# Wide attention: the value products of two pairs of heads in one block, in one bank, with one copy

## The chip, the cores and the metric

The kernel runs on one core of a Trainium2 chip. The metric is the device time of one execution in microseconds (us). The kernel before takes 1451.68 us (median of three runs, 1447.32 to 1453.41).

## The reference

The program is four layers on x of shape (8, 256, 128): each adds a gated attention with a context of the same shape, then a gated feed-forward. The change touches only the attention of layer 1, called wide attention here:

```python
xn = layernorm(x)                                    # gamma and beta are applied by the stage before
q = (xn @ w_q).reshape(B, SQ, 16, 64)                # 16 heads of 64 features, INNER = 1024
k, v = split(context @ w_kv)                         # likewise
scores = einsum('bqhd,bhkd->bhqk', q * 64**-0.5, k)  # 256 x 256 for each head
attn = softmax(scores)
out = einsum('bhqk,bkhd->bqhd', attn, v).reshape(B, SQ, 1024)
x = x + tanh(g_xattn[1]) * tanh(gate) * (out @ w_out + b_out)
```

All of it is computed in fp32 accuracy. Projections and scores run as fp32r products of a high and a low part, and the value product is a plain fp32 matmul.

## The kernel before

The stage walks over M = 64 steps m. A step is a pair of heads of one batch: b = m // 8 is the batch and p = m % 8 the pair. Each step has two halves, s = 0 and s = 1, one for each head; n = 2m + s counts heads. The five engines run the same loop, each with its own instruction list written out by hand, and meet only at semaphores. There is no planner: the order in each list is the order in the code.

**TensorE** in one step (lines 2759 to 2776): for s = 0 the scores of head n (`scores`, lines 2708 and 2709, four matmuls of 256 columns into one of two score banks), the query and key projection of step m+3 (`project`, lines 2672 to 2674, six matmuls into the one bank QKB), the turning of the probabilities of head n-3 (`turn`, line 2718, four transposes into one of two banks TRS), and the value product of step m-3 (`pv`, line 2731, four matmuls, each of which shows as two records). For s = 1 come the scores and the turning again. In steps with p = 3 to 6 a quarter of the next batch's value projection follows (`project_v`). After the step with p = 4, from m = 12 on, comes the output projection of the batch before (`out`, line 2741), and after p = 7, from m = 15 on, two transposes for the layer norm (`turn_ln`).

The value product writes one head's 64 output features to partitions 0 to 63 of the bank OB and the other head's to partitions 64 to 127. Its weights have 64 columns, where every other matmul of the stage has 128. It uses only columns 0 to 255 of the bank.

**ScalarE** (lines 2824 to 2856): for s = 0 the high part of the projection of step m+3 (`split`, line 2784), the exponentials of head n (line 2839, two of them, each with a read of its accumulated sum), and the copy of the value product of step m-3 out of OB (line 2847). For s = 1 it copies the turned probabilities of the odd head n-4 (line 2834) and then does the exponentials. In steps with p = 3 to 6 it copies a quarter of the projected values (`copy_v`, line 2790) at the end.

**VectorE** (lines 2929 to 2971): in each half the maximum of the scores of head n (line 2934), then reciprocal and scaling for head n-1 (lines 2904 and 2941); for s = 0 also the copy of the turned even head n-4 (line 2947) and the low part of the projection (line 2899). After `out` it adds to the residual and takes the statistics of the layer norm. **GpSimd** scales the other half of each head's probabilities (line 2886).

The semaphores that matter here: `scores(n)` waits for the exponentials of head n-2 (`p_ready`, line 2703), because there are two score banks. `project` waits for both parts of the projection before (line 2684). `turn(n)` waits for both scalings of head n and for the copy of head n-2 out of its bank. `pv(m)` waits for the copies of both turned heads, for the copy of the last product out of OB, and for the projected values. There are four buffers `pt` for turned heads.

Of the kernel before, what the change touches and what calls it, by code (L numbers as in the profile page):

```python
# [23 lines left out]
P = 128  # L24
B, S, D = 8, 256, 128
# [2565 lines left out]
def wide_attention(c, w, gate, next_loads):  # L2591
# [21 lines left out]
    bias_scaled, biased = sem("bias_scaled"), sem("residual_biased")  # L2613
    wh_ready, wl_ready, th_ready, tl_ready = (sem(n) for n in ("weights_high", "weights_low", "tokens_high", "tokens_low"))

    AHEAD, SLOTS = 3, 4
    KL, KH, Q = range(3)
    stacked = [sem(f"stacked{i}") for i in range(SLOTS)]
    in_slot = lambda m: (stacked[m % SLOTS], 64 * (m // SLOTS + 1))
# [1 line left out]
    with ExitStack() as own:  # L2621
# [7 lines left out]
        sm = sb("sm", [P, 4, TPB])  # L2629
        rs = sb("rs", [P, 4, TPB])  # L2630
        pn = sb("pn", [P, 4, TPB, S])
        pt = sb("pt", [P, 4, TPB, S])
        vv = sb("vv", [P, 2, TPB, H * W64])
        oT = sb("oT", [P, 2, NP, S])
        g2 = sb("g2", [P, 1])
# [7 lines left out]
        with nc.Block() as block:  # L2643
# [24 lines left out]
            @block.tensor  # L2668
            def _(pe):
                def split_product(o, left, right):  # L2670

                    pe.matmul(o, left[0], right[0], start=True, stop=False)
                    pe.matmul(o, left[0], right[1], start=False, stop=False)
                    return pe.matmul(o, left[1], right[0], start=False, stop=True)

                def wait_split(b, chunks):
                    pe.wait_ge(wh_ready, chunks)
                    pe.wait_ge(wl_ready, chunks)
                    pe.wait_ge(th_ready, 2 * (b + 1))
                    pe.wait_ge(tl_ready, 2 * (b + 1))  # L2680

                def project(m):
                    b, p = divmod(m, NP)
                    need(pe, lo_ready, m)
                    wait_split(b, 2 if p < NP // 2 and b == 0 else len(CHUNKS))
                    part = lambda k: [x[:, p * P:(p + 1) * P] for x in split_w[k]]
                    split_product(QKB[:, 0:S], part("Wk"), [x[:, b % 2, 1, :] for x in tok])
                    split_product(QKB[:, S:2 * S], part("Wq"), [x[:, b % 2, 0, :] for x in tok]).then_inc(qk_ready, 1)

                def project_v(b, i):  # L2690
                    t, half = divmod(i, 2)
                    need(pe, v_ready, 4 * b + i)
                    wait_split(b, 4)
                    split_product(VB[:, :], [x[:, b % 2, 1, t * P:(t + 1) * P] for x in tok],
                                  [x[:, half * 512:(half + 1) * 512] for x in split_w["Wv"]]).then_inc(vp_ready, 1)

                def scores(n):
                    m, s = divmod(n, 2)
                    if s == 0:
                        pe.wait_ge(*in_slot(m))  # L2700
                        if m == 0:
                            pe.wait_ge(zeroed, 1)
                    need(pe, p_ready, 2 * (n - 1))
                    for t in range(TPB):
                        o = NPS[n % 2][:, t * S:(t + 1) * S]
                        q = slice(t * P, (t + 1) * P)
                        both = stack[:, m % SLOTS, s, :, :]
                        pe.matmul(o, both[:, Q, q], both[:, KH, :], start=True, stop=False)
                        i = pe.matmul(o, both[:, Q, q], both[:, KL, :], start=False, stop=True)  # L2709
                    i.then_inc(n_ready, 1)  # L2710

                def turn(n):
                    pe.wait_ge(norm0_ready, n + 1)
                    pe.wait_ge(norm1_ready, n + 1)
                    need(pe, (pt_even, pt_odd)[n % 2], n // 2)
                    for k in range(TPB):
                        for t in range(TPB):
                            i = pe.transpose(TRS[n % 2][:, k * S + t * P:k * S + (t + 1) * P],  # L2718
                                             pn[:, n % 4, t, k * P:(k + 1) * P], c.ident[:])
                    i.then_inc(tr_ready, 1)  # L2720

                def pv(m):
                    b, p = divmod(m, NP)
                    pe.wait_ge(pt_even, m + 1)
                    pe.wait_ge(pt_odd, m + 1)
                    need(pe, o_ready, m)
                    pe.wait_ge(v_ready, 4 * (b + 1))
                    for k in range(TPB):
                        for s in range(2):
                            h = 2 * p + s  # L2730
                            i = pe.matmul(OB[W64 * s:W64 * (s + 1), 0:S], vv[:, b % 2, k, h * W64:(h + 1) * W64],
                                          pt[:, (2 * m + s) % 4, k, :], start=(k == 0), stop=(k == 1))
                    i.then_inc(pv_ready, 1)

                def out(b):
                    pe.wait_ge(o_ready, NP * (b + 1))
                    need(pe, xnT_ready, b)
                    for t in range(TPB):
                        o = MISC[:, t * D:(t + 1) * D]
                        for p in range(NP):  # L2740
                            i = pe.matmul(o, oT[:, b % 2, p, t * P:(t + 1) * P], w["Wo"][:, p * D:(p + 1) * D],
                                          start=(p == 0), stop=(p == NP - 1))
                    i.then_inc(po_ready, 1)

                def turn_ln(b):
                    pe.wait_ge(xn_ready, 2 * (b + 1))
                    for t in range(TPB):
                        i = pe.transpose(MISC[:, t * P:(t + 1) * P], xn[:, t, :], c.ident[:])
                    i.then_inc(xT_ready, 1)

                for s, all_loads in w["loaded"]:
                    pe.wait_ge(s, all_loads)
                project(0)
                project(1)
                project_v(0, 0)
                project(2)
                for i in range(1, 4):
                    project_v(0, i)
                for m in range(M + 8):
                    b, p = divmod(m, NP)  # L2760
                    for s in range(2):
                        n = 2 * m + s
                        if m < M:
                            scores(n)
                        if s == 0 and m + AHEAD < M:
                            project(m + AHEAD)
                        if 0 <= n - 3 < 2 * M:
                            turn(n - 3)
                        if s == 0 and 0 <= m - 3 < M:
                            pv(m - 3)  # L2770
                    if 3 <= p < 7 and b + 1 < B:
                        project_v(b + 1, p - 3)
                    if m >= 12 and (m - 12) % NP == 0 and (m - 12) // NP < B:
                        out((m - 12) // NP)
                    if m >= 15 and (m - 15) % NP == 0 and (m - 15) // NP < B:
                        turn_ln((m - 15) // NP)

            @block.scalar
            def _(act):
# [6 lines left out]
                def copy_v(b, i):  # L2786
                    t, half = divmod(i, 2)
                    act.wait_ge(vp_ready, 4 * b + i + 1)
                    need(act, pv_ready, NP * (b - 1))
                    act.copy(vv[:, b % 2, t, half * 512:(half + 1) * 512], VB[:, :]).then_inc(v_ready, 1)  # L2790

                for s, all_loads in w["loaded"]:
# [31 lines left out]
                for m in range(M + 8):  # L2824
                    b, p = divmod(m, NP)
                    for s in range(2):
# [3 lines left out]
                        if s == 1 and 0 <= n - 4 < 2 * M:  # L2830
                            k = n - 4
                            act.wait_ge(tr_ready, k + 1)
                            need(act, pv_ready, k // 2 - 1)
                            act.copy(pt[:, k % 4].rearrange("p t n -> p (t n)"), TRS[k % 2][:, :]).then_inc(pt_odd, 1)
                        if m < M:
                            act.wait_ge(max_ready, n + 1)
                            need(act, tr_ready, n - 3)
                            for t in range(TPB):
                                act.activation(pn[:, n % 4, t, :], NPS[n % 2][:, t * S:(t + 1) * S], ACT.Exp,  # L2839
                                               bias=nm[:, n % 4, t:t + 1],  # L2840
                                               accum_out=sm[:, n % 4, t:t + 1]).then_inc(p_ready, 1)
                        if s == 0 and 0 <= m - 3 < M:
                            k = m - 3
                            act.wait_ge(pv_ready, k + 1)
                            if k % NP == 0:
                                need(act, po_ready, k // NP - 1)
                            act.copy(oT[:, k // NP % 2, k % NP, :], OB[:, 0:S]).then_inc(o_ready, 1)
                    if p == 1 and b + 1 < B:
                        token_high(b + 1)
                    if 3 <= p < 7 and b + 1 < B:  # L2850
# [45 lines left out]
            def _(v):  # L2896
# [32 lines left out]
                for m in range(M + 8):  # L2929
                    for s in range(2):  # L2930
# [12 lines left out]
                        if s == 0 and 0 <= n - 4 < 2 * M:  # L2943
                            k = n - 4
                            v.wait_ge(tr_ready, k + 1)
                            need(v, pv_ready, k // 2 - 1)
                            v.tensor_copy(pt[:, k % 4].rearrange("p t n -> p (t n)"), TRS[k % 2][:, :]).then_inc(pt_even, 1)  # L2947
                        if s == 0 and m + AHEAD < M:
                            split(m + AHEAD)
                    if m >= 12 and (m - 12) % NP == 0 and (m - 12) // NP < B:  # L2950
# [248 lines left out]
```

## Time and profile before

| | |
|---|---|
| median of the runs | 1451.68 us |
| the profiled execution's own time | 1446.22 us |
| its span, first to last instruction | 1444.5 us |
| TensorE busy | 1232.8 us, 85% of the span |
| VectorE busy | 969.3 us, 67% |
| ScalarE busy | 749.8 us, 52% |
| GpSimd busy | 590.6 us, 41% |
| first and last value product (line 2731) | 405.6 us and 684.1 us after the span's start |

A busy share over the whole span says little here, because the program has eight stages with different limits. What counts is the stage that holds these value products. PE is TensorE's matmuls and PEld its weight loads; DVE is VectorE, ACT is ScalarE, POOL is GpSimd. A row of the timeline gives the start, the duration, the engine, the line, the operation, what is written and read, and how many instructions are merged in it. Matmuls overlap in the array, so the distance between two starts tells more than a duration.

### The profile page before, as it was taken

The page shows a single profiled execution, that of the slowest core. Times are in us where ns is not written, and L with a number is a line of the kernel's source. Part 1 is how long each engine was busy: PE and PEld are TensorE (multiplying, and loading weights), DVE is VectorE, ACT ScalarE, POOL GpSimd, SP SyncE. Part 2 cuts the span into 40 slices and gives each one's busy share as a digit, 9 for nine tenths or more (in the row PEclk, how much of TensorE's full clock was granted, in tenths as well). Part 3 has the DMA queues.
Part 4 walks back from the last instruction along what each step waited for, and adds up shares of the span by engine and source line. Part 5 has one row for each costly group of instructions (what it writes and reads, how often), then busy time and mean ns, then how long its engine had stood idle before and what let it go on. Part 6 is the DMA issues. An engine that isn't in the chain of part 4 may idle for free. (4 is left out here: it accounts for less than half of the span.)

```text
span 1444.5 us, 28538 instructions
## 1 busy us (share of the span) xinstructions
PE 1232.8 (85%) x8948; PEld 1006.2 (70%) x8948; DVE 969.3 (67%) x3043; ACT 749.8 (52%) x1777; POOL 590.6 (41%) x993
## 2 busy tenths in 40 slices
PE   3799968999499999999777888965948999789998
PEld 2677745799388888887665666744936777568886
DVE  5788744356487777776456787843348887687776
ACT  1366634110388777776422454642314556468886
POOL 7377820011155555555452011116055778522122
PEclk9999969899799999999886999966968999799999
DMA  3644163000276655653606643202136631042110
GB/s 71 106 78 58 21 213 111 0 2 1 72 190 153 149 148 144 150 145 88 125 7 86 104 73 48 32 10 47 33 71 121 112 53 27 6 85 67 52 44 15
DMA packets 105387, 112.47 MB, mean 78 GB/s; under 512 B 12937, under 2 KB 84873, under 8 KB 105241
## 3 DMA queue, kind: packets, MB, share of 16 engines
q1 hardware_dynamic: 103481, 107.05, 35.0%
q0 software_dynamic: 1760, 3.61, 1.3%
q8 instruction: 75, 1.23, 0.4%
q14 instruction: 71, 0.58, 0.2%
HBM read 31.42 MB, written 12.58 MB: 30 GB/s over the span
## 5 line engine op out<-in xcount | busy, mean ns | idle before, releaser
L2886 POOL TENSOR_SCALAR L_pn<-L_pn,L_rs 128x256 f32<-128x256 f32 x128 | 138.5, 1082 | 137.8 <-DVE L_rs L2904 134.2
L485 ACT ACTIVATE L_pt<-bank 128x384 f32<-128x384 f32 x256 | 122.5, 492 | 71.4 <-PE bank L355 69.8
L2839 ACT ACTIVATE L_pn<-bank,L_nm 128x256 f32<-128x256 f32 x256 | 119.9, 477 | 33.8 <-DVE L_nm L2934 33.1
L589 POOL TENSOR_SCALAR_AFFINE_SELECT L_pt<-L_pt 128x254 f32<-128x254 f32 x256 | 105.5, 412 | 75.5 <-ACT L_pt L485 73.8
L344 PE MATMUL bank<-L_k_stack,L_q_stack 128*128 128x192 f32 x512 | 122.9, 329 | 9.2 <-DVE L_mx L654 9.2
L2228 DVE TENSOR_TENSOR F_hl<-F_hs,F_hh 128x512 fp32r<-128x512 f32 x128 | 102.2, 824 | 35.9 <-ACT F_hh L2164 35.7
L2934 DVE TENSOR_REDUCE L_nm<-bank 128x2 f32<-128x512 f32 x128 | 87.9, 686 | 28.6 <-PE bank L2709 28.6
L1262 DVE TENSOR_REDUCE L_mx<-bank 128x2 f32<-128x512 f32 x128 | 85.3, 681 | 31.8 <-PE bank L962 31.1
L595 POOL TENSOR_SCALAR_AFFINE_SELECT L_pt<-L_pt 128x254 f32<-128x254 f32 x256 | 105.6, 413 | 0.0
L355 PE MATMUL bank<-L_q_stack,L_k_stack 128*128 128x192 f32 x512 | 99.5, 279 | 2.5 <-DMA L_q_stack<-L_sh 2.3
L344 PEld LDWEIGHTS bank<-L_k_stack,L_q_stack 128*128 128x128 f32 x512 | 90.9, 208 | 14.7 <-DVE L_mx L654 12.7
L2202 POOL TENSOR_TENSOR F_sums<-F_sums 128x512 f32<-128x512 f32 x28 | 38.8, 1384 | 143.3 <-DVE F_sums L2242 143.3
L1116 ACT ACTIVATE L_pt<-bank 128x512 f32<-128x512 f32 x128 | 74.7, 600 | 39.0 <-PE bank L972 37.5
L658 DVE TENSOR_REDUCE L_mx<-bank 128x2 f32<-128x384 f32 x128 | 70.5, 550 | 36.3 <-PE bank L344 35.2
L2161 ACT ACTIVATE F_hs<-bank 128x512 f32<-128x512 f32 x128 | 76.1, 594 | 23.1 <-PE bank L2102 22.0
L1542 PEld LDWEIGHTS bank<-place_first,F_ht 128*128 128x128 f32 x768 | 87.4, 193 | 0.6
L1542 PE MATMUL bank<-place_first,F_ht 128*128 128x128 f32 x768 | 87.6, 276 | 0.0
L2164 ACT CAST F_hh<-F_hs 128x512 fp32r<-128x512 f32 x128 | 79.5, 621 | 13.3 <-PE bank L2115 2.5
L654 DVE CUSTOM_DVE_ANT_0 L_banded_scores<-bank,window_mask 128x192 bf16<-128x192 f32 x256 | 79.7, 348 | 7.6 <-PE bank L344 6.8
L962 PE MATMUL bank<-L_k_stack,L_q_stack 128*128 128x256 f32 x256 | 66.5, 349 | 20.5 <-DVE L_mx L1262 15.3
L355 PEld LDWEIGHTS bank<-L_q_stack,L_k_stack 128*128 128x128 f32 x512 | 77.5, 193 | 6.4 <-ACT L_pt L485 3.6
L2718 PE MATMUL bank<-ident,L_pn 128*128 128x128 f32 x512 | 77.2, 274 | 1.9 <-DVE L_pt L2947 1.9
(454 smaller groups left out, 3473.3 us busy)
## 6 DMA issues: line engine op xcount, KB each, us to landing
L_stack<-L_parts SPq DMA_DIRECT2D x128, 192.0 KB, 2.9
L_stack<-L_parts SPq DMA_DIRECT2D x128, 128.0 KB, 3.0
L_q_stack<-L_parts SPq DMA_DIRECT2D x144, 64.0 KB
L_k_stack<-L_parts SPq DMA_DIRECT2D x144, 64.0 KB
expert_rows<-zrow SPq DMA_DIRECT2D x8, 1024.0 KB, 9.5
F_gb<-gate_rows SPq DMA_DIRECT2D x32, 256.0 KB, 3.5
L_k_stack<-ones SPq DMA_DIRECT2D x5, 832.0 KB
L_ct<-in_ctxT SPq DMA_DIRECT2D x32, 128.0 KB, 4.3
```

What stands on the lines that cost most here:

```text
L344: m = pe.matmul(NPS[n % 2][:, t * W:(t + 1) * W], QS[:, r, h, t * P:(t + 1) * P], KS[:, r, h, lo[t]:lo[t] + W], start=not masked, stop=Tru ...
L355: m = pe.matmul(TPS[n % 2][:, t * W:(t + 1) * W], KS[:, r, h, t * P:(t + 1) * P], QS[:, r, h, lo[t]:lo[t] + W], start=True, stop=True)
L485: act.activation(pt[:, n % PR, :, :], src, ACT.Exp, scale=scale).then_inc(p_ready, 1)
L589: g.affine_select(out=far, in_=far, compare_op=ALU.is_ge, fill=0.0, base=-1, pattern=[[WINDOW, TPB], [-1, P - 1]], channel_multiplier=1).t ...
L595: g.affine_select(out=near, in_=near, compare_op=ALU.is_ge, fill=0.0, base=WINDOW, pattern=[[-WINDOW, TPB], [1, P - 1]], channel_multiplie ...
L654: i = v.tensor_tensor_reduce(banded_scores[:, t, :], NPS[n % 2][:, t * W:(t + 1) * W], w["mask"][:, t, :], 1.0, NEG, ALU.add, ALU.max, mx[ ...
L1262: v.tensor_reduce(mx[:, u % 2, h, :], NPS[n % 2][:, :].rearrange("p (t n) -> p t n", t=TPB), AX.X, ALU.max).then_inc(max_ready, 1)
L1542: m = pe.matmul(YB[n % 2][:, t * D:(t + 1) * D], ht[:, k % HR, f, t * P:(t + 1) * P], w["W2"][:, (x * FT + f) * D:(x * FT + f + 1) * D], s ...
L2228: v.tensor_tensor(hl[:, n % HRING, :], hs[:, f, :], hh[:, n % HRING, :].bitcast(F32), ALU.subtract).then_inc(hl_ready, 1)
L2839: act.activation(pn[:, n % 4, t, :], NPS[n % 2][:, t * S:(t + 1) * S], ACT.Exp, bias=nm[:, n % 4, t:t + 1], accum_out=sm[:, n % 4, t:t + 1 ...
L2886: g.tensor_scalar(pn[:, n % 4, 0, :], pn[:, n % 4, 0, :], rs[:, n % 4, 0:1], None, ALU.mult).then_inc(norm0_ready, 1)
L2934: v.tensor_reduce(nm[:, n % 4, :], NPS[n % 2][:, :].rearrange("p (t n) -> p t n", t=TPB), AX.X, ALU.max, negate=True).then_inc(max_ready, 1)
```

## The change

`pv` runs in every second step only, for two steps at once: in even m it computes the products of steps m-4 and m-3. The second pair of heads goes to columns 256 to 511 of the same bank. One ScalarE copy of 512 columns takes both pairs out, in place of two of 256. The buffers of turned heads go from four to eight, and the counts of the semaphores `pv_ready` and `o_ready` are halved to match. The order of everything else on every engine stays as it was.

```diff
-    AHEAD, SLOTS = 3, 4
+    AHEAD, SLOTS, PT = 3, 4, 8
...
-        pt = sb("pt", [P, 4, TPB, S])
+        pt = sb("pt", [P, PT, TPB, S])
...
                 def pv(m):
+
                     b, p = divmod(m, NP)
-                    pe.wait_ge(pt_even, m + 1)
-                    pe.wait_ge(pt_odd, m + 1)
-                    need(pe, o_ready, m)
+                    pe.wait_ge(pt_even, m + 2)
+                    pe.wait_ge(pt_odd, m + 2)
+                    need(pe, o_ready, m // 2)
                     pe.wait_ge(v_ready, 4 * (b + 1))
-                    for k in range(TPB):
-                        for s in range(2):
-                            h = 2 * p + s
-                            i = pe.matmul(OB[W64 * s:W64 * (s + 1), 0:S], vv[:, b % 2, k, h * W64:(h + 1) * W64],
-                                          pt[:, (2 * m + s) % 4, k, :], start=(k == 0), stop=(k == 1))
+                    for j in range(2):
+                        for k in range(TPB):
+                            for s in range(2):
+                                h = 2 * (p + j) + s
+                                i = pe.matmul(OB[W64 * s:W64 * (s + 1), j * S:(j + 1) * S],
+                                              vv[:, b % 2, k, h * W64:(h + 1) * W64],
+                                              pt[:, (2 * (m + j) + s) % PT, k, :], start=(k == 0), stop=(k == 1))
                     i.then_inc(pv_ready, 1)
...
-                        if s == 0 and 0 <= m - 3 < M:
-                            pv(m - 3)
+                        if s == 0 and m % 2 == 0 and 0 <= m - 4 < M:
+                            pv(m - 4)
...
-                            need(act, pv_ready, k // 2 - 1)
-                            act.copy(pt[:, k % 4].rearrange("p t n -> p (t n)"), TRS[k % 2][:, :]).then_inc(pt_odd, 1)
+                            need(act, pv_ready, (k - PT) // 4 + 1)
+                            act.copy(pt[:, k % PT].rearrange("p t n -> p (t n)"), TRS[k % 2][:, :]).then_inc(pt_odd, 1)
...
-                        if s == 0 and 0 <= m - 3 < M:
-                            k = m - 3
-                            act.wait_ge(pv_ready, k + 1)
+                        if s == 0 and m % 2 == 0 and 0 <= m - 4 < M:
+                            k = m - 4
+                            act.wait_ge(pv_ready, k // 2 + 1)
                             if k % NP == 0:
                                 need(act, po_ready, k // NP - 1)
-                            act.copy(oT[:, k // NP % 2, k % NP, :], OB[:, 0:S]).then_inc(o_ready, 1)
+                            act.copy(oT[:, k // NP % 2, k % NP:k % NP + 2, :].rearrange("p a n -> p (a n)"),
+                                     OB[:, :]).then_inc(o_ready, 1)
```

VectorE's copy of the even heads changes its buffer number and its wait in the same way. `out` and `copy_v` wait for half the counts.

## Rows read from the trace of the kernel before

**Rows 1.** The page: busy time of an engine, and TensorE's granted clock in 40 slices
```profile
PE 1232.8 (85%) x8948; PEld 1006.2 (70%) x8948; DVE 969.3 (67%) x3043; ACT 749.8 (52%) x1777; POOL 590.6 (41%) x993
PEclk9999969899799999999886999966968999799999
```
**Rows 2.** Busy time by stretch: length, then each engine's, then clock, DMA
```profile
411.00:661.00 250.00, 250.00 (x1954) 207.96 (x1953) 200.06 (x487) 199.50 (x656) 138.29 (x142) 1.00 0.62 153
```
**Rows 3.** Timeline of TensorE, step m = 41 (p = 1), to the start of m = 42
```profile
575.51 0.36 PE L2708 MATMUL bank<-L_stack 128*128 128x256 f32 x1
...
576.07 0.28 PE L2672 MATMUL bank<-L_tokens_h,L_Wkh 128*128 128x256 f32 x1
...
576.78 0.60 PE L2718 MATMUL bank<-ident,L_pn 128*128 128x128 f32 x4
577.31 1.08 PE L2731 MATMUL bank<-L_pt,L_vv 128*64 128x256 f32 x8
578.33 0.39 PE L2708 MATMUL bank<-L_stack 128*128 128x256 f32 x1
578.55 0.28 PE L2709 MATMUL bank<-L_stack 128*128 128x256 f32 x1
...
578.91 0.60 PE L2718 MATMUL bank<-ident,L_pn 128*128 128x128 f32 x4
579.26 0.36 PE L2708 MATMUL bank<-L_stack 128*128 128x256 f32 x1
```
**Rows 4.** Timeline of TensorE: a value product whole, and without its first two records
```profile
573.56 1.08 PE L2731 MATMUL bank<-L_pt,L_vv 128*64 128x256 f32 x8
...
573.83 0.82 PE L2731 MATMUL bank<-L_pt,L_vv 128*64 128x256 f32 x6
```
**Rows 5.** Waits, 411 to 661 us: who waited for whom, total, times, longest
```profile
PEld bank L2708 <- ACT L_pn L2839: 18.8, 49, 0.4
```
**Rows 6.** Timeline of ScalarE, second exponentials of step 40 to those of 41
```profile
576.08 0.48 ACT L2839 ACTIVATE L_pn<-bank,L_nm 128x256 f32<-128x256 f32 x1 [0.53 <-DVE L_nm L2934]
...
577.00 0.58 ACT L2784 CAST L_parts<-bank 128x512 fp32r<-128x512 f32 x1
577.46 0.50 ACT L2839 ACTIVATE L_pn<-bank,L_nm 128x256 f32<-128x256 f32 x1
...
578.28 0.23 ACT L2839 ACTIVATION_READ_ACCUMULATOR L_pn<-bank,L_nm 128x1 f32 x1
...
578.71 0.59 ACT L2834 COPY L_pt<-bank 128x512 f32<-128x512 f32 x1
579.83 0.48 ACT L2839 ACTIVATE L_pn<-bank,L_nm 128x256 f32<-128x256 f32 x1 [0.53 <-DVE L_nm L2934]
```
**Rows 7.** Timeline of VectorE, the maximum of step 41's second scores
```profile
579.11 0.69 DVE L2934 TENSOR_REDUCE L_nm<-bank 128x2 f32<-128x512 f32 x1 [0.22 <-PE bank L2709]
```
**Rows 8.** Timeline, steps 37 to 39 (p = 5 to 7), value projection and after the output projection
```profile
558.88 0.36 PE L2708 MATMUL bank<-L_stack 128*128 128x256 f32 x1
...
561.07 0.47 ACT L2839 ACTIVATE L_pn<-bank,L_nm 128x256 f32<-128x256 f32 x1
...
564.24 0.58 ACT L2790 COPY L_vv<-bank 128x512 f32<-128x512 f32 x1
...
565.14 1.08 PE L2731 MATMUL bank<-L_pt,L_vv 128*64 128x256 f32 x8
...
569.58 1.08 PE L2731 MATMUL bank<-L_pt,L_vv 128*64 128x256 f32 x8
```
**Rows 9.** Timeline, the last value product and its copy
```profile
683.63 1.08 PE L2731 MATMUL bank<-L_pt,L_vv 128*64 128x256 f32 x8 [1.01 <-ACT L_pt L2834]
684.75 0.37 ACT L2847 COPY L_oT<-bank 128x256 f32<-128x256 f32 x1 [1.22 <-PE bank L2731]
```
**Rows 10.** Busy time by stretch around a fall of the clock in a later stage
```profile
824.10:827.50 3.40, 1.36 (x10) 1.16 (x11) 2.86 (x11) 1.39 (x3) 0.00 (x0) 1.00 0.82 98
827.60:831.00 3.40, 3.40 (x24) 1.70 (x23) 2.16 (x7) 0.97 (x2) 0.00 (x0) 0.50 0.56 139
```

More of the change, by code:

```diff
@@ L2723, in pv @@
                     b, p = divmod(m, NP)
-                    pe.wait_ge(pt_even, m + 1)
-                    pe.wait_ge(pt_odd, m + 1)
-                    need(pe, o_ready, m)
+                    pe.wait_ge(pt_even, m + 2)
+                    pe.wait_ge(pt_odd, m + 2)
+                    need(pe, o_ready, m // 2)
                     pe.wait_ge(v_ready, 4 * (b + 1))
-                    for k in range(TPB):
-                        for s in range(2):
-                            h = 2 * p + s
-                            i = pe.matmul(OB[W64 * s:W64 * (s + 1), 0:S], vv[:, b % 2, k, h * W64:(h + 1) * W64],
-                                          pt[:, (2 * m + s) % 4, k, :], start=(k == 0), stop=(k == 1))
+                    for j in range(2):
[5 more added lines that the diff above has]
+                                              pt[:, (2 * (m + j) + s) % PT, k, :], start=(k == 0), stop=(k == 1))
                     i.then_inc(pv_ready, 1)
                 def out(b):
-                    pe.wait_ge(o_ready, NP * (b + 1))
+                    pe.wait_ge(o_ready, NP // 2 * (b + 1))
                     need(pe, xnT_ready, b)
@@ L2788, in copy_v @@
                     act.wait_ge(vp_ready, 4 * b + i + 1)
-                    need(act, pv_ready, NP * (b - 1))
+                    need(act, pv_ready, NP // 2 * (b - 1))
                     act.copy(vv[:, b % 2, t, half * 512:(half + 1) * 512], VB[:, :]).then_inc(v_ready, 1)
@@ L2945, in _ @@
                             v.wait_ge(tr_ready, k + 1)
-                            need(v, pv_ready, k // 2 - 1)
-                            v.tensor_copy(pt[:, k % 4].rearrange("p t n -> p (t n)"), TRS[k % 2][:, :]).then_inc(pt_even, 1)
+                            need(v, pv_ready, (k - PT) // 4 + 1)
+                            v.tensor_copy(pt[:, k % PT].rearrange("p t n -> p (t n)"), TRS[k % 2][:, :]).then_inc(pt_even, 1)
                         if s == 0 and m + AHEAD < M:
```

## The prediction, made before the changed kernel was run

> **What bounds the kernel now.** I read the page first [rows 1]: TensorE is the busiest engine, but 85% is a mean over eight stages. The busy times by stretch say what holds in the stage that changes: from 411 to 661 us TensorE is busy in all 250.00 us at the full clock (1.00, 2.4 GHz), while VectorE has 200.06, ScalarE 199.50 and GpSimd 138.29 us [rows 2]. So TensorE's own order sets the pace, but two engines follow at 80%, which will matter.
>
> The timeline of TensorE shows where it loses time although it never looks idle. The four transposes start at 576.78, the last of them at 576.78 + 0.60 - 0.27 = 577.11 (a transpose lasts 0.27). The value product starts at 577.31, the next scores at 578.33 and their second matmul at 578.55 [rows 3]. From 577.11 to 578.55 are 1.44 us. The array's own work in it is less. A value product is four couples of records (two heads, side by side in 64 columns each). The couples after the first follow each other in (0.82 - 0.38) / 2 = 0.22, more exactly 0.215 us [rows 4], so four are 0.86. One transpose step is 0.11 (0.33 / 3) and one score step 0.12. Sum 1.09. Each trip into the product and back therefore costs 1.44 - 1.09 = **0.35 us** beside its work: before the first matmul, in its first couple (573.56 to 573.83, 0.27), after the last, and in the first scores. That is no wait for data: the waits name the exponentials before these scores (49 times, 18.8 us) [rows 5], but the exponentials that line 2703 asks for are those from 576.08, and behind them `split` starts at 577.00, over a microsecond before 578.33 [rows 3, 6].
>
> **What the change removes.** 64 products become 32 blocks of two, so 32 trips go: 32 x 0.35 = **11.3 us**, if TensorE stays the bound. The Trainium skill, "TensorEngine Tiling (Array Packing)", section "Tiling Modes", says that changing the tiling mode drains TensorE. By that alone the whole 11.3 us come back, a rival below.
>
> ScalarE has one copy of 512 columns (0.59, as line 2834 [rows 6]) for two of 256 (0.37 [rows 9]): a little less work, and not on the path while TensorE bounds.
>
> **What the change moves.** The work of TensorE in a step becomes uneven. An odd step has no product. From scores to scores it is 0.56 (575.51 to 576.07) + 0.71 (to 576.78) + 0.35 (turning, then straight on: 578.91 to 579.26) + 0.58 (578.33 to 578.91, here without the slow first scores 0.56) + 0.35 = 2.53 us [rows 3]. In that step the other engines have as much to do as before. I follow the chain that passes through it, from the start of the scores that follow the block (time 0, in the trace 578.33):
> - maximum at 0.78 (579.11), exponentials of head 2m+1 at 1.50 (579.83) [rows 6, 7]
> - these take 0.92 (576.08 to 577.00), then `split` takes 0.46 (577.00 to 577.46), then the exponentials of head 2m+2 end 1.05 after their start (577.46 to 578.28 + 0.23) [rows 6]; 0.03 for the signal, as from the end of the maximum (579.80) to 579.83
> - the scores of head 2m+4 may start at 1.50 + 0.92 + 0.46 + 1.05 + 0.03 = **3.96**.
>
> TensorE is there at 0.58 + 0.35 + 2.53 = **3.46**. So it waits **0.50 us** in each pair of steps that has nothing else on TensorE, more than the 0.35 that the trip gives back. The same sum in the kernel before has a product of 1.2 us in the odd step, and no wait.
>
> Other pairs of a batch have cover. A value projection adds 0.69 to TensorE (565.14 to 569.58 is 4.44; 573.56 to 577.31 is 3.75) and its copy about 0.46 to ScalarE (of the form of `split`; start-to-start, the row says 0.58) [rows 3, 4, 8]. `turn_ln` adds 0.23 (569.58 to 573.56 is 3.98) [rows 4, 8].
> - p = 0, 1: no cover, +0.35 - 0.50 = -0.15
> - p = 2, 3: projection in the odd step, TensorE 4.15 against 3.96, no wait: +0.35
> - p = 4, 5: projections in both, and `out` between them. After `out` the exponentials start 2.19 after the scores (558.88 to 561.07) [rows 8] and end at 3.27 with the signal; TensorE needs the result at 2.53 + 0.69 = 3.22. About +0.35
> - p = 6, 7: projection in the even step only. The odd step starts at 1.62, `split` can start 1.49 later (575.51 to 577.00) at 3.11, and the chain ends at 3.11 + 0.46 + 1.05 + 0.03 = 4.65; TensorE is there at 3.46 + 0.69 + 0.23 = 4.38. Wait 0.27: +0.08
>
> Sum for a batch 0.63 us, for the six middle ones 3.8. Batch 0 has only the pairs p = 4 to 7, the last without `turn_ln`: +0.2. The last batch has no value projection: -0.3 for p = 0 to 3, and after them the chain binds before and after alike.
>
> **The ends.** At the end of the stage the last product is on the path [rows 9]: it is now two, 4 x 0.215 = 0.86 more, and its copy 0.22 longer. That costs 1.1 us. At the start step 3 loses its product while TensorE is not yet full, so that part of it is paid later: between 0 and 1.2 us, I take 0.5.
>
> **Edits at nothing.** Eight buffers loosen a wait that was not in force (no wait of lines 2834 or 2947 stands in the profile); if the cover of the buffers went, the copies would wait for the block, here they don't. The block waits for the turned heads up to 2m-1, copied in the odd step before, some 2 us early. One bank OB: its copy ends about 0.6 us after the block, the next block comes over 5 us later. ScalarE now waits for a longer block ahead of that copy; behind it stand the copy of an odd head (0.59) and the exponentials of head 2m+1. The last couple of the block starts about 0.31 before time 0 and ends at 0.07; with steps of 0.46 the two copies are through at 1.0, before the maximum (1.50). SP's and GpSimd's lists are the same.
>
> **Sum.** 3.8 + 0.2 - 0.3 - 1.1 - 0.5 = 2.1 us less. The profiled execution goes from its own 1446.2 (span 1444.5) to 1444.1. The median of the runs shown lies 5.5 above it, so the predicted median is 1451.7 - 2.1 = **1449.6 us**. What a measurement of this kernel can tell from no change is about 0.5%, 7.3 us; this lies within.
>
> **Rivals.**
> - **A, the whole trip time comes back.** For it: TensorE is full in the stage [rows 2] and other engines have 20% left. Against: the chain of 3.96 us above, each term a row. If ScalarE's part overlaps better than I count, the gain is 11.3 - 1.6 = 9.7: **1442.0 us**.
> - **B, slower by the odd step.** ScalarE's steps take their recorded durations rather than the start-to-start distances when it runs in a burst: `split` 0.58 instead of 0.46, both exponentials' tails, 0.2 instead of 0.1, and the same for the copy. The chain ends at about 4.5, the wait is 1.04 in p = 0, 1 (-0.69), 0.35 in p = 2, 3 (0), 0.8 in p = 6, 7 (-0.45). That is -1.1 in a batch less +0.35 for p = 4, 5, some 6 us, with the ends 8: **1459 us**. It decides against the change from a chain of about 4.2 on. Against: 576.08 to 577.46 ran back to back at the short distances [rows 6].
> - **C, the clock.** The new waits of 0.5 us let the clock fall. A stretch in which TensorE was busy in 1.36 of 3.40 us stands ahead of 3.40 us at 0.50, 1.2 GHz [rows 10], which would take 1.7 us each. Once in each batch it is 14 us: **1463 us**. Against: the new pairs keep TensorE busy 7.1 of 7.7 us, and the stage has no fall now. The skill's "TensorE: Matmul & The Clock Gate", section "A second HAM failure mode: psum-queue depth-cycling", tells of a clock that swings where TensorE idles briefly between groups; no row of this stage shows it.
> - **D, the trip isn't saved**, since its cost belongs to each product and not to the switch. The waits of 0.50 and 0.27 are then unpaid: 0.77 in each of six batches, 0.5 and 1.0 in the first and the last, 6.1, with the ends some 8 us: **1459 us**. Against: within a product the couples after the first run at 0.215 [rows 4].
>
> **Chances.** My forecast and what lies near it (part of the waits, within 7.3 us) 0.62; A, or so near it that it is over 0.5%, 0.22; B 0.08; C 0.05; D 0.03. Faster 0.22, same 0.62, slower 0.16. The range: A at its full size is 1442.0; above, my forecast with waits of 0.2 more in every pair ends at 1456. Range 1441.5 to 1456.5; the forecast's own is 1444.5 to 1455.
>
> **What would show it.** The line 2731 in blocks of 16 records, 1.56 us from first to last start (0.27 + 6 x 0.215) against two of 0.70, 32 times. In p = 0 and 1 of the middle batches a period of 7.65 us for two steps against 3.98 + 3.75 with its `turn_ln`, less that 0.23; a wait of line 2708 for line 2839 of 0.5 us at the start of even steps; TensorE busy below 100% between 411 and 661. Periods that shrink by 0.35 in every pair speak for A, `split` and exponentials at longer distances for B, a PEclk below 1.00 in the stage for C, couples that keep 0.27 in mid-block for D.

## The result, and the profile after

The changed kernel takes 1464.85 us (median of 11 runs, 1455.61 to 1466.69), the kernel before 1448.12 us in the runs beside it. The ratio is 1.0112 with a 95% interval of 1.0093 to 1.0130: **slower by 1.1%, some 16.7 us**. I had forecast 2.1 us less than the 1451.68 known then, with a range whose upper end was 1456.5; the result lies outside it.

The page of the changed kernel, its busy times and its clock:

```profile
PE 1231.6 (84%) x8948; PEld 1012.1 (69%) x8948; DVE 968.8 (66%) x3043; ACT 749.1 (51%) x1745; POOL 592.0 (40%) x993
PEclk9999969899699999999886999976967999699999
```

Against [rows 1] the engines do the same work. ScalarE has 32 instructions fewer, the halved copies. The loss is idle time, and the stretch of [rows 2] and four periods of one batch say where it lies (columns as there):

```profile
411.00:661.00 250.00, 233.82 (x1851) 199.51 (x1851) 186.66 (x461) 188.19 (x593) 131.90 (x136) 1.00 0.58 145
...
553.01:561.62 8.61, 8.07 (x64) 6.77 (x63) 7.16 (x18) 7.69 (x25) 6.04 (x8) 1.00 0.68 167
561.62:574.93 13.31, 12.31 (x99) 10.89 (x99) 7.88 (x22) 7.64 (x24) 5.05 (x6) 1.00 0.44 110
574.93:583.62 8.69, 8.25 (x66) 6.96 (x65) 7.16 (x19) 7.06 (x24) 5.09 (x7) 1.00 0.60 143
583.62:591.55 7.93, 7.39 (x61) 6.22 (x61) 6.58 (x16) 6.51 (x22) 4.22 (x4) 1.00 0.67 165
```

TensorE was busy in all 250.00 us and is now in 233.82. The clock stays at 1.00. The four lower rows run from one block of products to the next: from p = 2 to 4, 4 to 6, 6 to 0 and 0 to 2. Each holds 0.44 to 1.00 us in which TensorE idles, with or without a value projection. Before, the same periods were 8.20, 12.48, 8.42 and 7.50 us. The batch takes 38.5 us instead of 36.6.

The batches are not the whole difference of the two profiled executions, 20.3 us of span. From the first to the seventh output projection it is 11.9 us (230.11 against 218.22), in the last batch 1.8, and from the stage's first scores to the first output projection 2.0 (55.30 against 53.28). The rest, 1.8 us ahead of the first scores and 2.8 behind the last output projection, lies outside the stage.

The waits of TensorE in the stretch name the instruction that is late (who waited for whom, total, times, longest):

```profile
PE bank L2718 <- DVE L_pt L2951: 15.3, 25, 1.0
PE bank L2718 <- POOL L_pn L2890: 0.6, 1, 0.6
PE bank L2708 <- ACT L_pn L2842: 0.2, 1, 0.2
```

The transposes wait 25 times for VectorE's copy of the turned even head (line 2951, 2947 before). The scores' wait for the exponentials, which I had forecast, is hardly there. The timeline of the steps m = 32 and 33 (p = 0, 1) shows the mechanism:

```profile
545.09 1.95 PE L2733 MATMUL bank<-L_pt,L_vv 128*64 128x256 f32 x16
...
546.97 0.39 PE L2708 MATMUL bank<-L_stack 128*128 128x256 f32 x1
...
547.54 0.60 PE L2718 MATMUL bank<-ident,L_pn 128*128 128x128 f32 x4
...
547.75 0.69 DVE L2938 TENSOR_REDUCE L_nm<-bank 128x2 f32<-128x512 f32 x1 [1.18 <-PE bank L2709]
...
548.35 0.15 DVE L2908 RECIPROCAL L_rs<-L_sm 128x2 f32<-128x2 f32 x1
...
548.47 0.47 ACT L2842 ACTIVATE L_pn<-bank,L_nm 128x256 f32<-128x256 f32 x1 [0.31 <-DVE L_nm L2938]
...
548.81 0.68 DVE L2938 TENSOR_REDUCE L_nm<-bank 128x2 f32<-128x512 f32 x1
...
549.29 0.20 ACT L2842 ACTIVATION_READ_ACCUMULATOR L_pn<-bank,L_nm 128x1 f32 x1
...
549.53 0.17 DVE L2908 RECIPROCAL L_rs<-L_sm 128x2 f32<-128x2 f32 x1
...
549.55 0.39 PE L2708 MATMUL bank<-L_stack 128*128 128x256 f32 x1
...
549.73 0.35 DVE L2945 TENSOR_SCALAR L_pn<-L_pn,L_rs 128x256 f32<-128x256 f32 x1
...
550.00 0.68 DVE L2951 COPY L_pt<-bank 128x512 f32<-128x512 f32 x1
...
550.83 0.63 PE L2718 MATMUL bank<-ident,L_pn 128*128 128x128 f32 x4 [0.54 <-DVE L_pt L2951]
```

The block (545.09) stands ahead of the second scores of the even step (546.97), so VectorE idles 1.18 us before their maximum (547.75). From there to the copy that frees the bank of head 2m-2 (550.00) are 2.25 us, and VectorE works through them almost without a pause: maximum, reciprocal and scaling, the maximum of the next head (548.81), reciprocal and scaling again, copy. The exponentials of head 2m+1 end at 549.49, and the second reciprocal follows at 549.53. It could hardly have come sooner: behind a maximum the next instruction starts 0.60 us after it (547.75 to 548.35), here at 549.41. So the wait for the exponentials is worth 0.12 us of the delay, and the rest is VectorE's own list. The copy's data had been there since 548.14, when the transposes of 547.54 ended.

The transposes of head 2m need that bank. Without a wait they start 0.58 after their scores, at 550.13; they start at 550.83, 0.70 us late. The transposes' row calls 0.54 of this idle. In the kernel before, the copy came just as long after that maximum:

```profile
575.36 0.69 DVE L2934 TENSOR_REDUCE L_nm<-bank 128x2 f32<-128x512 f32 x1 [0.45 <-PE bank L2709]
...
577.61 0.68 DVE L2947 COPY L_pt<-bank 128x512 f32<-128x512 f32 x1
```

That is 2.25 us too, but the copy ended at 578.29 and the transposes came at 578.91 [rows 3], 0.62 later, since a product of 1.2 us stood ahead of them. Without a product in the odd step TensorE arrives before the copy has ended.

The longest wait, after the output projection (p = 5), has no exponentials in it at all. They had ended 4.7 us before the reciprocal. There the statistics of the layer norm (lines 2964 and 2967) stand ahead of the maximum:

```profile
570.02 0.25 DVE L2967 BATCH_NORM_AGGREGATE L_mv<-L_st 128x2 f32<-128x6 f32 x2
570.18 0.66 DVE L2938 TENSOR_REDUCE L_nm<-bank 128x2 f32<-128x512 f32 x1
570.76 0.16 DVE L2908 RECIPROCAL L_rs<-L_sm 128x2 f32<-128x2 f32 x1
...
571.22 0.68 DVE L2951 COPY L_pt<-bank 128x512 f32<-128x512 f32 x1
...
572.05 0.63 PE L2718 MATMUL bank<-ident,L_pn 128*128 128x128 f32 x4 [1.00 <-DVE L_pt L2951]
```

### The profile page after: what moved, and what is told of

Same layout as the page of the kernel before. It is cut to its first block and busy times, and to the rows that moved or that the text cites. A ratio compares the mean times of both kernels' runs of the same rounds, so it can differ in the third digit from the quotient of the medians.

```text
span 1464.8 us, 28438 instructions
## 1 busy us (share of the span) xinstructions
PE 1231.6 (84%) x8948; PEld 1012.1 (69%) x8948; DVE 968.8 (66%) x3043; ACT 749.1 (51%) x1745; POOL 592.0 (40%) x993
## 5 line engine op out<-in xcount | busy, mean ns | idle before, releaser
L2164 ACT CAST F_hh<-F_hs 128x512 fp32r<-128x512 f32 x128 | 79.5, 621 | 11.9 <-PE bank L2115 1.5
```

## The experiments

The theory after the comparison, called T in the expectations: the order of VectorE's list couples the copy to exponentials that the block has delayed. As the rows above show, the order of the list is most of it and the coupling to the exponentials 0.12 us or nothing. E6 takes the exponentials out and leaves the list as it is. B2 there is the rival that the block or its wide copy costs by its length or place in itself.

**E1, the copy first.** VectorE copies the turned even head right after the maximum:

```diff
+                        if s == 0 and 0 <= n - 4 < 2 * M:
+                            ...                        # the copy (line 2951)
                         if 0 <= n - 1 < 2 * M:
                             recip(n - 1)
                         ...
-                        if s == 0 and 0 <= n - 4 < 2 * M:
-                            ...
```

> The changed kernel with one edit: VectorE copies the turned even head (line 2951) right after the maximum, ahead of the reciprocal and the scaling of head n-1. Theory T: in the odd step the turning of head 2m waits for this copy, because the copy stands behind a reciprocal that needs the exponentials of head 2m+1, which started only after the block. The copy then comes about 0.6 us earlier in its step and needs nothing new, so the wait of the transposes (line 2718) for it, 0.71 us in p = 0 and 1 now, goes; next late are the scores of the next even step, which wait for the exponentials, some 0.5 us in p = 0, 1 and none in p = 2 to 5. Periods of two steps: 7.65 (now 7.92), 7.9 (now 8.62), 8.4 (now 8.69), 12.2 (now 13.31). About 2.5 us in each batch: 1447 us, the same as before the change. Rival B2, that the longer block or its wide copy is itself what costs: no change, 1465.

Measured: 1451.36 us, ratio to the kernel before 1.0048 (1.0024 to 1.0072), where 1447 was expected. Over half of the loss is gone: 13.5 us by the medians, some 9 by the ratios, and 8.2 in the traces from the first to the seventh output projection (221.89 against 230.11). The waits in the stretch and the passage answering to the one above (a block in p = 0):

```profile
PE bank L2708 <- ACT L_pn L2842: 3.7, 8, 1.8
PE bank L2718 <- DVE L_pt L2944: 3.3, 6, 0.5
```
```profile
541.80 0.39 PE L2708 MATMUL bank<-L_stack 128*128 128x256 f32 x1
...
545.08 0.63 PE L2718 MATMUL bank<-ident,L_pn 128*128 128x128 f32 x4
545.87 0.36 PE L2708 MATMUL bank<-L_stack 128*128 128x256 f32 x1 [0.17 <-ACT L_pn L2842]
```

The wait for the copy falls from 25 times to six, the steps after the output projection, where VectorE's statistics still stand ahead of it. Now the chain that I had predicted shows: from the scores after the block to those of the next even step are 545.87 - 541.80 = 4.07 us, where I had 3.96. TensorE's own work between them is 3.52 us by the distances of the rows before, so it loses 0.55 us, though its rows call only 0.17 idle. Periods were 7.74 (p = 0 to 2), 8.04, 12.86 and 8.42 us. The expectation of 12.2 for the third missed, and with it most of the 4 us between 1447 and 1451.

**E2, the copy last.** The same copy, behind the low part of the projection:

```diff
+                        if s == 0 and m + AHEAD < M:
+                            split(m + AHEAD)
                         if s == 0 and 0 <= n - 4 < 2 * M:
                             ...                        # the copy
-                        if s == 0 and m + AHEAD < M:
-                            split(m + AHEAD)
```

> The changed kernel with the same copy moved the other way, behind the low part of the projection (line 2903). Theory T: the transposes wait some 0.6 us more in each of about 28 pairs of steps, 10 to 17 us slower than the changed kernel, 1475 to 1482 us. Rival B2: no change, 1465, since VectorE has the same work.

Measured: 1483.98 us, ratio 1.0268 (1.0240 to 1.0296), by the medians 19 us over the changed kernel for a delay of one VectorE instruction (0.60 from start to start), and 2 us above the range that was expected. In the traces the time from the first to the seventh output projection grows by 15.2 us (245.33 against 230.11). The wait doubles:

```profile
PE bank L2718 <- DVE L_pt L2953: 30.1, 24, 1.6
```

The periods grow by 0.61 (p = 0 to 2), 0.61, 0.60 and 0.74. E1 and E2 together show by dose that the copy's place is what costs; they don't say what makes it late. B2 falls in the form that the block costs wherever VectorE's copy stands.

**E3, eight buffers alone.** The kernel before with `pt` of eight buffers and `need(..., pv_ready, k // 2 - 3)`:

> The kernel before with eight buffers of turned heads and nothing else of the change. Theory T and my prediction: no wait was in force there, 1448 us, within 0.3%. Rival: the larger tile moves other tiles and costs or gives something by itself: over 0.5% from 1448.

Measured: 1447.09 us, ratio 1.0005 (0.9987 to 1.0024). No effect, as predicted.

**E4, two narrow copies.** In the changed kernel ScalarE takes the block out in halves:

```diff
-                            act.copy(oT[:, k // NP % 2, k % NP:k % NP + 2, :].rearrange("p a n -> p (a n)"),
-                                     OB[:, :]).then_inc(o_ready, 1)
+                            act.copy(oT[:, k // NP % 2, k % NP, :], OB[:, 0:S])
+                            act.copy(oT[:, k // NP % 2, k % NP + 1, :], OB[:, S:2 * S]).then_inc(o_ready, 1)
```

> The changed kernel, but ScalarE takes the block's two products out with two copies of 256 columns instead of one of 512. Theory T: the copies together take some 0.1 us more, ScalarE waits for the maximum anyway, so within 2 us of the changed kernel, 1463 to 1467. Rival B2 in its form that the wide copy holds ScalarE up: a difference of over 5 us.

Measured: 1463.77 us, ratio 1.0122 (1.0094 to 1.0149), as the changed kernel; from the first to the seventh output projection its trace has 230.17 us, the changed kernel 230.11. In the batches the wide copy neither gives nor costs anything.

**E5, two visits for each product.** It prices the trip by adding trips. In the kernel before, `pv(m, k)` computes half k of the contraction in half s = k of the step:

```diff
-                        if s == 0 and 0 <= m - 3 < M:
-                            pv(m - 3)
+                        if 0 <= m - 3 < M:
+                            pv(m - 3, s)
```

> The kernel before (one product in each step, four buffers), but each product is computed in two visits: its first half of the contraction in the first half of the step, its second half in the second. ScalarE's copy of it moves to the second half of the step to match. This measures the price of a trip into the 64-column products and back by itself: 64 trips more. If TensorE bounds the stage, as in the kernel before, and a trip costs the 0.35 us that I read from the starts: 64 x 0.35 = 22 us more, 1469. Rival: the 0.35 us is partly a shadow of the trace or lies under other waits: under 10 us more, under 1456.

Measured: 1468.19 us, 21 us over the kernel before beside it; ratio 1.0152 (1.0111 to 1.0193). The starts show the trip again:

```profile
499.95 0.60 PE L2718 MATMUL bank<-ident,L_pn 128*128 128x128 f32 x4
500.48 0.65 PE L2731 MATMUL bank<-L_pt,L_vv 128*64 128x256 f32 x4
501.06 0.39 PE L2708 MATMUL bank<-L_stack 128*128 128x256 f32 x1
501.29 0.28 PE L2709 MATMUL bank<-L_stack 128*128 128x256 f32 x1
```

From the last transpose (499.95 + 0.33) to the second matmul of the scores are 1.01 us, for 0.11 + 2 x 0.215 + 0.12 = 0.66 of work: again 0.35. From output projection to output projection a batch takes 39.75 us instead of 36.60 for eight trips more, 0.39 each. The price holds to 0.04 us.

**E6, the block after the second scores.** In the changed kernel the block moves into the second half of the even step, between scores and transposes, and ScalarE's copy behind that half's exponentials:

```diff
-                        if 0 <= n - 3 < 2 * M:
-                            turn(n - 3)
-                        if s == 0 and m % 2 == 0 and 0 <= m - 4 < M:
+                        if s == 1 and m % 2 == 0 and 0 <= m - 4 < M:
                             pv(m - 4)
+                        if 0 <= n - 3 < 2 * M:
+                            turn(n - 3)
```

> The changed kernel with the block of two products after the second scores of the even step instead of ahead of them, and ScalarE's wide copy after the exponentials of that half. Theory T says that the block hurt because it stood ahead of scores for which VectorE and ScalarE were waiting, so that they idled over it and were late in the odd step. Now the maximum of head 2m+1 runs beside the block. The reciprocal and scaling ahead of VectorE's copy are then ready at once, but copy and odd step are still as short of time: the transposes of head 2m wait about 0.35 us for it in place of 0.71, and the scores of the next even step up to 0.5 us for the exponentials in p = 0, 1. About 1.5 us better in each batch: 1452 to 1456. Rival B2 (the block costs by its length wherever it stands): 1463 or more.

Measured: 1457.25 us, ratio 1.0060 (1.0035 to 1.0085), 1 us above the range that was expected. The same block with the same list of VectorE costs about half as much where the scores ahead of it give the others work. What is left is the copy again:

```profile
PE bank L2718 <- DVE L_pt L2951: 12.1, 26, 1.0
```

In the odd step p = 1 of this run:

```profile
544.62 0.20 ACT L2842 ACTIVATION_READ_ACCUMULATOR L_pn<-bank,L_nm 128x1 f32 x1
...
545.21 0.69 DVE L2938 TENSOR_REDUCE L_nm<-bank 128x2 f32<-128x512 f32 x1 [0.99 <-PE bank L2709]
...
545.82 0.15 DVE L2908 RECIPROCAL L_rs<-L_sm 128x2 f32<-128x2 f32 x1
...
546.28 0.68 DVE L2951 COPY L_pt<-bank 128x512 f32<-128x512 f32 x1
...
547.11 0.63 PE L2718 MATMUL bank<-ident,L_pn 128*128 128x128 f32 x4 [0.31 <-DVE L_pt L2951]
```

The exponentials end at 544.82, a full microsecond before the reciprocal (545.82), and nothing delays VectorE but the scores of its own step. TensorE still idles 0.31 us for the copy. So the coupling to the exponentials is not what makes the wait: a maximum, a reciprocal and a scaling ahead of the copy are enough in a step without a product.

**E7, both moves.** E6 with the copy first.

> The same with VectorE's copy of the turned even head right after the maximum. Theory T: the wait of the transposes goes but for the step after the output projection; left are the exponentials, 0.5 us in p = 0, 1 and 0.3 in p = 6, 7, against 0.35 us saved in each pair: within 3 us of the kernel before, 1444 to 1449, and not slower than the kernel with the copy moved alone (1451).

Measured: 1449.53 us, ratio 1.0020 (0.9991 to 1.0048), half a microsecond above the range that was expected. No difference from the kernel before can be told.

**E8, the statistics beside the block.** E1 with the residual and the statistics of the layer norm moved to the even step p = 6, behind `split`, and GpSimd's part ahead of its step p = 6:

```diff
-                    if m >= 12 and (m - 12) % NP == 0 and (m - 12) // NP < B:
+                        if s == 0 and m >= 14 and (m - 14) % NP == 0 and (m - 14) // NP < B:
                             ...                        # scalar_tensor_tensor, bn_stats, bn_aggr
```

> The changed kernel with VectorE's copy first, and with the residual and the statistics of the layer norm (lines 2957 to 2963 of the kernel before) moved from the step after the output projection into the even step p = 6, beside the block, where VectorE waits over 1 us for scores; GpSimd's part moves along. In the kernel with the copy first, the period from p = 4 to 6 is 12.86 us against 12.48 before the change, and the trace shows the transposes waiting 0.54 us for the copy behind these statistics. Theory T: that wait goes, the period falls to 12.1 to 12.3 us, 3 to 5 us less in all than with the copy alone: 1446 to 1449. Rival: the wait only moves into p = 6, 7 and the time stays at 1451.

Measured: 1450.54 us, ratio 1.0014 (0.9990 to 1.0038). The median lies above the 1446 to 1449 that was expected. In the stage the forecast held: the period from p = 4 to 6 is 12.16 us, no wait for the copy is left, and TensorE is busy in 247.61 us:

```profile
PE bank L2708 <- ACT L_pn L2842: 2.3, 10, 0.6
...
411.00:661.00 250.00, 247.61 (x1956) 210.64 (x1955) 196.33 (x490) 197.81 (x632) 138.11 (x142) 1.00 0.62 153
```

From the first to the last of seven output projections it takes 217.19 us, the kernel before 218.22: the batches are 1.0 us in all faster than before. The medians don't resolve that, nor the 4 us against E1.

**E9, all three moves:** the block after the second scores, the copy first, the statistics in p = 6.

> The changed kernel with all three moves: block of products after the second scores of the even step, VectorE's copy first, and the residual and statistics beside the block in p = 6. Theory T: the block after the scores had a period of 12.81 us from p = 4 to 6 from the statistics alone; it falls to 12.1, the others stay (8.47, 7.77, 7.84), 36.2 us for a batch against 36.6 of the kernel before, some 3 us in all less the longer end: 1443 to 1446, not clearly apart from the kernel before. Rival: moves that each help don't add, since ScalarE's chain takes over: 1447 or more.

Measured: 1446.59 us beside 1445.89 of the kernel before, ratio 0.9998 (0.9978 to 1.0018), between the 1443 to 1446 of the theory and the 1447 of the rival. The batch is 36.4 us (7.78, 7.84, 12.12 and 8.63), not 36.2, and the seven output projections span 217.45 us. The last period grew where I had left it at 8.47. The rival has it that the moves don't add, but its reason, ScalarE's chain, isn't what this period shows: VectorE goes without a pause from the layer norm's output (line 2974) to the maximum of p = 7, its copy starts 4.52 us after the block's start instead of 4.35 in E7, and the transposes behind it 5.34 instead of 5.18. The time is no better than that of the kernel before, and no version's is.

**E10, the copy first without the change.**

> The kernel before with VectorE's copy of the turned even head ahead of the reciprocal, without the change. Theory T: TensorE never waits for this copy while a product stands in every step, so the order is free: 1447, within 0.2%. Rival, that the copy ahead of the reciprocal is better in any case (then its gain in the changed kernel says nothing of the block): over 5 us less.

Measured: 1445.88 us beside 1445.89, ratio 1.0006 (0.9986 to 1.0027). In the kernel before the copy's place is free. What it gives in the changed kernel belongs to the interplay with the odd step that has no product.

## Why the prediction was wrong

**The trip costs 0.35 us, and 32 of them go: right** (32 x 0.35 is 11.2 us, where the prediction has 11.3). The block shows 16 records in 1.57 us from first to last start, the couples in mid-block at 0.215. From the last transpose before a block to the second matmul of the scores after it are 2.30 us (552.81 to 555.11 around the block of 553.01), where the work is 8 x 0.215 + 0.11 + 0.12 = 1.95: 0.35 once, for two products. E5 gave 21 us for 64 trips against 22.

**The odd step is short of time: right as a mechanism.** TensorE is through with it before the other engines are.

**The wait that follows: this step failed.** The wait of the transposes for VectorE's copy stands in no term of the sum, which puts it at nothing. I followed one chain out of the block, maximum, exponentials, `split`, exponentials, scores of head 2m+4, and found 3.96 us against 3.46. That chain exists (4.07 in E1). But VectorE's list is needed earlier in TensorE's: maximum of head 2m+1, reciprocal and scaling, maximum of head 2m+2, reciprocal and scaling, copy of head 2m-2, transposes of head 2m. The distances were in the trace of the kernel before. In my clock (0 at the scores after the block) the first maximum is at 0.78 and the copy 2.25 later, at 3.03; it ends at 3.71. The transposes are due at 0.58 + 0.35 + 1.27 + 0.35 + 0.56 = 3.11. That is a wait of 0.60, and the trace has the copy at 3.03 to the hundredth and the transposes at 3.86. The exponentials of head 2m+1 add only 0.12 of it: with the reciprocal straight behind the maximum the copy ends at 3.59 and the wait is still 0.48. I had written down `turn`'s wait for that copy, but checked the copies only against the block, and took VectorE for an engine with 20% to spare.

**The cover: failed with it.** A wait in front of the scores is covered by a value projection in the odd step. A wait in front of the transposes isn't, since the projection comes after them. So p = 2, 3, where I booked +0.35, lost 0.41. After the output projection the residual and statistics stand ahead of that copy as well: TensorE idled 1.00 us there, and p = 4 to 6 lost 0.83 where I booked +0.35. For p = 0 and 6 I booked -0.15 and +0.08 and got -0.43 and -0.27. The batch's sum was +0.63 by my count and is -1.94 by these four, over six batches 11.9 us where I had 3.8 the other way.

**The end of the stage: right in size for the last block.** From the last block to the output projection are now 702.65 - 700.03 = 2.62 us, before 685.18 - 683.63 = 1.55:

```profile
700.03 1.95 PE L2733 MATMUL bank<-L_pt,L_vv 128*64 128x256 f32 x16 [0.72 <-issue]
702.65 1.60 PE L2744 MATMUL bank<-place_middle,L_oT 128*128 128x128 f32 x12 [0.68 <-ACT L_oT L2850]
```

That is 1.07 where I had 1.1. The start I had at 0.5 us. From the stage's first scores to the first output projection it takes 55.30 us, 2.0 more than before, and 1.3 more in E4, whose batches run like those of the changed kernel. The waits for the copy lie in it too; how much of it is the missing product wasn't separated.

**The edits at nothing: right** for the buffers (E3) and for the copy's width (E4), wrong for VectorE's copy, as above.

**The rivals.** B had the right sign at a chance of 0.08, and its time of 1459 us is nearer to the result than my forecast, but its mechanism is wrong: `split` and the exponentials keep their short distances (0.92 from 548.47 to 549.39). C has 1463 us, close to the measured time by luck: the clock stays at 1.00. D has 1459 us and falls as well, since the couples in mid-block run at 0.215 and the trip was saved. A would have needed a stage without either chain; even E8 and E9, in which no wait for the copy is left, keep waits for the exponentials (2.3 and 3.0 us in the stretch) and give back only about 1 us in the batches. What I left out of the range was a wait that I hadn't traced at all.

The Trainium skill, "TensorEngine Tiling (Array Packing)", section "Tiling Modes", says that a change of tiling mode drains TensorE. E5 is in line with it, with 0.35 to 0.39 us for a trip there and back. What it means for the time depends on the other engines: here the 11.2 us that came back were more than lost again to TensorE's waits for VectorE's copy, 15.3 us from 411 to 661 us alone.

## What to carry to other kernels

When work on the bounding engine is bunched, its work stays the same and the trips between its parts go, but the engines at 80% are fed unevenly: for each instruction of the bounding engine in the lighter step, write down every semaphore it waits for and follow each one back through the in-order list of the engine that gives it, not only the longest chain of data. Here it was an instruction that had been ready for 1.86 us but was queued behind other work, and moving it ahead was a cheap test. Take the distances from the trace, and leave out no engine because its busy share is 80%. If a long block can't be split, put it behind the instruction whose result the others wait for (E6).

## What the hardware showed

A product of 64 columns among those of 128 costs 0.35 us for going there and back, whatever its length (0.35 each time with 4, 8 and 16 records), although no row of the profile books it as idle time of the matmuls. The profile books part of it on the weight loads as a wait for exponentials, which here had ended over a microsecond before [rows 5]. From the last transpose to the second matmul of the scores, with no product between them, are 0.23 us (542.71 to 542.94 in E1), nothing beyond the two steps. Whether it is the 64 columns or another property of the product that costs wasn't tested.
